# A routed feed-forward kernel: four narrow tiles take the token-stationary second product

### What does this kernel compute?

```python
def ffn(x):                                   # x: 4096 x 256, layer-normalised
    router_probs = softmax(x @ Wr)            # 8 experts
    expert_idx   = argmax(router_probs)
    p_max        = max(router_probs)
    h   = gelu(x @ W1[e] + b1[e])             # 256 -> 1024, exact gelu
    out = h @ W2[e] + b2[e]                   # 1024 -> 256
    return p_max * (out of the token's own expert)

x = x + 0.5 * ffn(layernorm(x))
x = x + ssm(layernorm(x))                     # diagonal complex recurrence, 128 states
x = x + 0.5 * ffn(layernorm(x))
```

### Which lines change?

The places of the walk stay as they were, now under a name of their own, `BETWEEN`. The range of slots that are taken by columns, `COLUMNS`, becomes empty. So `by_columns(q)` is false for every tile: `product2_columns`, `copy_columns` and `turn_back` are never called, `product2` takes these four tiles too, and `result(q)` runs in its usual place on VectorE.

```diff
 FIRST_LOW = NW - 3
-COLUMNS = (NJ + 2, NT - 1)
+BETWEEN = (NJ + 2, NT - 1)
+COLUMNS = (NJ + 3, NJ + 3)
...
         order = list(range(NJ))
-        for k, q in enumerate(range(*COLUMNS)):
+        for k, q in enumerate(range(*BETWEEN)):
             order.insert(18 + 5 * k, q)
         order += [q for q in range(NJ, NT) if q not in order]
```

### What did one profiled run look like?

One profiled execution on the slowest core, in us unless ns is written; L12 is line 12 of the kernel. 1 busy time (PEld: TensorE's weight loads), 2 busy tenths in 40 slices (PEclk: granted clock), 3 DMA queues, 4 the chain that ended last, 5 costly groups with the idle time before them and its releaser, 6 DMA issues.

```text
span 609.6 us, 19149 instructions
## 1 busy us (share of the span) xinstructions
PE 548.2 (90%) x6756; PEld 505.4 (83%) x6756; DVE 465.6 (76%) x1001; ACT 411.5 (67%) x974; POOL 287.4 (47%) x326
## 2 busy tenths in 40 slices
PE   5993148999999999999999989599999999999996
PEld 5992047999999999999977768489999999999996
DVE  5778997888887878787849996766766667676674
ACT  3898978766677676777355763186667776767773
POOL 0024065656555556563244141555555555565632
PEclk9999999999999999999999995799999999999999
DMA  7999102111111121121081213111111111211210
GB/s 248 368 370 377 40 26 96 55 55 55 46 45 55 46 54 43 39 59 34 16 279 52 87 70 124 36 37 55 54 54 44 46 55 45 55 46 38 58 32 16
DMA packets 34875, 51.98 MB, mean 85 GB/s; under 512 B 6747, under 2 KB 27933, under 8 KB 34528
## 3 DMA queue, kind: packets, MB, share of 16 engines
q1 hardware_dynamic: 24800, 31.93, 15.3%
q0 software_dynamic: 9984, 18.83, 11.5%
HBM read 37.98 MB, written 14.59 MB: 86 GB/s over the span
## 4 chain that ended last, share of the span: by engine, by line
PE 76%; DVE 10%; issue 5%; DMA 4%; POOL 3%; SPq 1%; ACT 0%; POOLq 0%; DVEq 0%; ACTq 0%
PE banks L1262 31%; PE banks L1284 10%; PE banks L1286 10%; PE banks L1285 10%; PE banks L1195 4%; PE banks L1237 3%; DVE weights_arena L1121 2%; PE banks L1167 2%; DMA weights_arena<-x_after_ffn 2%; POOL weights_arena L423 1%; DMA recf<-records,sorti 1%; DVE weights_arena L1118 1%; DVE weights_arena L1102 1%; DVE weights_arena L1130 1%; PE banks L1394 1%
## 5 line engine op out<-in xcount | busy, mean ns | idle before, releaser
L616 ACT ACTIVATE weights_arena<-banks,b1t,inv 128x128 f32<-128x128 f32 (+7 forms) x624 | 220.1, 459 | 32.4 <-PE banks L1262 32.4
L1262 PE MATMUL banks<-weights_arena 128*128 128x128 f16 (+7 forms) x3744 | 207.0, 214 | 2.2 <-DVE weights_arena L947 1.0
L1262 PEld LDWEIGHTS banks<-weights_arena 128*128 x3744 | 199.3, 98 | 6.2 <-issue 5.2
L1284 PE MATMUL banks<-weights_arena 128*128 (+3 forms) x560 | 152.7, 273 | 0.3 <-issue 0.3
L1286 PE MATMUL banks<-weights_arena 128*128 (+3 forms) x560 | 152.6, 273 | 0.0
L1285 PE MATMUL banks<-weights_arena 128*128 (+3 forms) x560 | 152.6, 273 | 0.0
L961 DVE TENSOR_SCALAR weights_arena<-weights_arena,hscale 128x512 f16<-128x512 f32 (+5 forms) x156 | 73.4, 471 | 59.4 <-ACT weights_arena L616 58.5
L964 DVE SCALAR_TENSOR_TENSOR weights_arena<-weights_arena,hscale 128x512 f16<-128x512 f32 (+5 forms) x156 | 109.8, 704 | 5.6
L590 ACT ACTIVATE weights_arena<-banks,xscale 128x256 f16<-128x256 f32 (+7 forms) x78 | 35.5, 456 | 82.8 <-PE banks L1237 82.5
L423 POOL DMA_INDIRECT recf<-records,sorti x78 | 76.6, 982 | 23.8 <-issue 22.9
L429 POOL DMA_INDIRECT x_after_ffn<-weights_arena,sorti x39 | 41.3, 1059 | 73.5 <-DVE weights_arena L985 64.3
(11 more groups left out here) (225 smaller groups left out, 718.4 us busy)
## 6 DMA issues: line engine op xcount, KB each, us to landing
weights_arena<-L_ffn_W SPq DMA_DIRECT2D x16, 1024.0 KB, 12.6
weights_arena<-x_after_ffn SPq DMA_DIRECT2D x8, 516.0 KB, 7.1
weights_arena<-L_attn_u SPq DMA_DIRECT2D x8, 512.0 KB, 11.0
x_after_ssm<-weights_arena SPq DMA_DIRECT2D x8, 512.0 KB, 2.9
weights_arena<-L_ffn_b SPq DMA_DIRECT2D x2, 1024.0 KB, 5.2
recf<-records,sorti POOLq DMA_INDIRECT x78, 2.4
weights_arena<-L_attn_u,sorti POOLq DMA_INDIRECT x39, 3.0
x_after_ffn<-weights_arena,sorti POOLq DMA_INDIRECT x39, 2.5
```

Source lines behind the costliest of these rows:

```text
L616: last = act.activation(hb[q % 2][:, f, 0:width(q)], src, ACT.Gelu, bias=b1t[:, bass.ds(e * FC + f, 1)], scale=inv1[:, bass.ds(e, 1)])
L1262: last = pe.matmul(acc[:, f * P:f * P + n_cols], weights[wpart * DC + d], xts[q % 2][:, xpart, d, 0:n_cols], start=(n == 0), stop=(n == 5))
L1284: pe.matmul(acc, hs[q % 2][:, 0, f, of], high, start=(f == 0), stop=False)
```

### How long did it take before?

| what | value |
|---|---|
| median of 3 runs | 608.63 us (608.29 to 612.01) |
| the profiled execution | 611.41 us, its span 609.6 us |
| TensorE (PE) busy | 548.2 us, 90% of the span |
| VectorE (DVE), ScalarE (ACT), GpSimd (POOL) busy | 465.6, 411.5, 287.4 us |
| TensorE's share of the chain that ended last | 76% |
| PE and ACT busy in 150 to 300 us | 148.87 and 104.74 of 150.00 us |
| 64-token tile, phase 1: first matmul by columns, next transpose | 223.04, 224.69 us |
| 48-token tile, phase 1: the same | 248.85, 250.38 us |
| 16-token tile, phase 2: first and last start of its 24 matmuls with tokens stationary | 601.66, 604.18 us |
| granted clock, 150 to 300 us | 1.00 |

### What happened to the run time?

Slower: a run takes 0.93% more time than it did.

The kernel with the change took 614.65 us (median; 613.47 to 617.39), the kernel before in the same rounds 609.25 us (606.86 to 612.01). The ratio is 1.0093, 95% interval 1.0067 to 1.012: 5.4 us slower, with an interval of some 4.1 to 7.3 us. The forecast was 611.8 us in a range of 609.6 to 613.6; the direction held, the time lies above the range.

The account below looks back on a forecast made before the run. The prediction took TensorE to bound both expert phases: four tiles go from 8.9 to 10.5 us a phase, adding 1.6 us a phase and 3.2 us in both; forecast 611.8 us, range 609.6 to 613.6.

Parts of the forecast that it names:

- its turning back: On TensorE behind each pass by columns: turning the result back takes 0.22 us, saved by the change.
- that longer stream: TensorE, four tiles' second product: the change adds 0.1, 0.4, 0.5 and 0.5 us, 1.6 us a phase, 3.2 in both.
- TensorE's stream bounds the phases: Both expert phases: from 150 to 300 us TensorE is busy 148.87 of 150.00 us, ScalarE 104.74.
- Taking a copy per tile off ScalarE: ScalarE in the expert phases: removing a copy per tile was claimed to be worth nothing.
- 24 matmuls of 256 streamed columns cost 2.62 us whatever the number of tokens: Second product of each changed tile on TensorE: matmuls start 0.11 us apart; four tiles make 10.5 us a phase.
- its forecast of +0.1 us: 80-token tile's second product on TensorE: 2.62 us after, against 2.5 us before, adding 0.1 us a phase.
- The stall of 0.30 us: TensorE behind a pass by columns: transpose to first product takes 0.52 us where 0.21 or 0.22 is usual.
- the 1.61 us counted for the pass: 32-token tile before the change: TensorE held from the first matmul by columns to the next transpose, 1.61 us.
- the sum: Four tiles on TensorE: 8.9 us a phase before (pass, stall, turning back), 10.5 us after.
- the low number of matmuls makes the stall vanish: TensorE behind the four tiles' passes: the low matmul count removes the sequencer's stall of 0.30 us.
- The full tiles keep the same pitch without a stall behind them: Full tiles' second product on TensorE: matmuls also start 0.11 us apart, with no stall behind the pass.
- The strongest way out that was named: Pass by columns has unbooked costs on VectorE or the sequencer; at 0.45 us a tile, a wash at 608.2 us.

### Why was the prediction wrong in size and right in direction?

The main cause of the slowdown: TensorE is the limit in both expert phases, and the second product with the tokens stationary (24 matmuls, 2.62 us) occupies it longer for the tiles of 64, 48 and 32 tokens than the pass by columns did, together with that pass's stall and its turning back. Each phase became 2.3 us longer (187.93 us from fixed point to fixed point, for 185.63), 4.6 us in all. Of these, 3.0 us are that longer stream, which was forecast as 3.2 us, and 1.6 us are lost at the two edges of the narrow passes, which the forecast had at nothing.

The miss in the time is 2.85 us (614.65 for 611.8). 1.4 us are the phases (4.6 for 3.2); 0.8 us are the medians' difference of 5.4 us above the 4.6 us of the phases; 0.6 us are the start, since the forecast added to 608.63 us, the median of three runs, and that of ten was 609.25 us.

- **TensorE's stream bounds the phases: held.** With the change, TensorE is busy for the whole 180 us from 110 to 290 us. With one of the three partial products left out in the four tiles the phases shrank by 6.99 us, which is 64 matmuls at 0.109 us each. Taking a copy per tile off ScalarE brought no gain that any row shows, as forecast.
- **24 matmuls of 256 streamed columns cost 2.62 us whatever the number of tokens: held inside the pass.** The 80-token pass took 196.63 to 199.25 us, and its forecast of +0.1 us came out as 0.10 and 0.22 us. The stall of 0.30 us that stood behind every pass by columns, between the transpose and the first product, went away. The forecast says that the profile calls this stall issue; in the rows of the 32-token tile the mark of 0.25 us of issue stands ahead of the transpose, at a second gap, which is inside the 1.61 us counted for the pass. Both gaps are in the sum once, so the sum stands. That the low number of matmuls makes the stall vanish was assumed; the stall did vanish, its cause was not tested.
- **"The full tiles keep the same pitch without a stall behind them", taken over for the narrow ones: this step failed.** The sum had no term for going from a stationary operand of 128 columns to one of 64 or fewer and back. It costs 0.26 us per tile: the first matmul of the 64-token pass comes 0.10 us late, with its weights loaded only as it starts and not during the product ahead, and behind the pass the transpose is 0.10 us late and the next product another 0.05. With the same tiles padded to 128 stationary columns each phase was 0.78 us shorter, 1.56 us in all, and 1.5 us longer than before: 3.0 us in both, nearly the 3.2 us forecast. So the missing term is 1.56 of the 4.6 us. 80 tokens pay nothing. The Trainium skill, page TensorEngine Tiling (Array Packing), section Key Properties, states that a change of tiling mode drains TensorE, and under Available Configurations lists 128x64 and 128x32 as modes. The trace fits that, with 0.26 us for both changes together; that these matmuls run in such a mode is not shown by any row.
- **The rows to see it were in the trace of before.** The last matmul of the 96-token tile starts at 601.46 us and the first of the 16-token tile, right behind it, at 601.66, 0.20 us apart where 0.11 is the pitch. The pitch was taken from the 16-token tile without its edge. The transposes of tiles with 64, 48, 32 and 16 tokens, whose stationary operand has as many rows, show the same in every profile: the 64-token tile's starts 0.20 us behind the last matmul (210.12 to 210.32), and those of 80 and 96 tokens 0.11 us. Both kernels have these, so they are no part of the difference.

```profile
601.35 0.27 PE L1285 MATMUL banks<-weights_arena 128*96 x1
601.46 0.27 PE L1286 MATMUL banks<-weights_arena 128*96 x1
601.66 0.28 PE L1284 MATMUL banks<-weights_arena 128*16 x1
...
210.12 0.27 PE L1286 MATMUL banks<-weights_arena 128*128 x1
210.32 0.33 PE L1237 MATMUL banks<-ident,weights_arena 64*128 64x64 f32 x2
210.59 1.62 PE L1262 MATMUL banks<-weights_arena 128*128 128x128 f16 x26
```

- **The range was too narrow for the metric.** The medians' difference came out at 5.4 us in one set of rounds and 3.3 us in another, with 4.6 us in the phases of both traces. The kernel before, unchanged, took from 606.86 to 613.02 us; the range of 4 us was set on three times of it. Part of the spread is TensorE's clock in the state-space stage, which this change doesn't touch: TensorE is busy for some 85 of 100 us there, its granted clock falls to half (1.2 of 2.4 GHz) for short pieces, and the stretch took 117.96 us with 10.2 us at half clock and 119.84 us with 20.5 us. Another part is the stretch ahead of the first phase, 106.03 to 107.13 us in three profiles of the kernel before.
- **The strongest way out that was named, hidden costs of the pass by columns: did not occur.** 0.45 us a tile would have eaten up the whole loss. With the tiles padded, each phase is 1.5 us longer than before where the sum has 1.6, which leaves at most some 0.02 us a tile for such costs; the hidden cost sat on the other side.

### What carries over to other kernels?

For a narrow tile on a busy TensorE, count the streamed columns of both forms: tokens stationary streams all output columns for every weight block (24 x 0.109 us here, for 80 tokens as for 16), weights stationary gets shorter with the tokens, but adds the copy, the turning back and a possible stall; here they were equal at 80 tokens, and the pass by columns won by some 0.5 us at 64 tokens and below against padded tiles, and by 0.7 to 0.8 us against tiles as they are. If a tile with 64 or fewer stationary columns stands between full ones, read the starts at its two edges, and try padding its stationary side, where the rows of the result that this adds can be left unread. Compare traces between fixed points inside the stage that changed when the whole time spreads by more than the effect.

### What was not expected of the hardware?

- Padding the stationary operand from 64, 48 or 32 columns to 128 makes the pass 0.26 us shorter at its edges and costs nothing inside. The run doesn't separate the loaded columns from the result's partitions, which went to 128 together with them.
- The border lies between 64 and 80 columns as far as these tiles show (64, 48, 32 and 16 pay; 80, 96 and 112 do not); nothing in between was tried. Transposes whose stationary operand has 64 rows or fewer pay the same 0.10 us at their start, and those of 80 and 96 rows do not.
- The expert phases repeat to 0.02 us (phase 1) and 0.2 us (phase 2) over three profiles of the kernel before, and to 0.01 us over two of the change, while whole runs of it spread by 6.2 us (606.86 to 613.02).
- The profile's 2.8 us of longer span understated the change: the kernel before happened to have some 10 us more at half clock between the phases, and that stretch took 1.9 us more. At half clock for 72 to 75 us ahead of the phases, by contrast, three other executions lost nothing.
